# Recutting the setup, the table build, the engine split and the issue order of an eight-core hybrid block

### What is the reference?

```python
# 1. token mixer: x is (16, 192, 64, 2), complex coefficients per token (192) and state (64), length 512
dt = exp(log_dt); A = -exp(inv_A_real) + 1j * A_imag; dtA = A * dt
Cc = (B * C) * (exp(dtA) - 1) / A
h = 2 * einsum('chn,hnl->chl', Cc, exp(dtA[:, :, None] * arange(512))).real     # (16, 192, 512)
# 2. gated delta rule on layernorm(h): 16 heads, key 16, value 32, causal conv of 4 taps on q, k, v
q, k, v = silu(conv(q)), silu(conv(k)), silu(conv(v)); q, k = l2norm(q) * SCALE, l2norm(k)
g = -exp(A_log) * softplus(xn @ a_w.T + dt_bias); beta = 2 * sigmoid(xn @ b_w.T + ...)
# per token: S = S * exp(g); delta = (v - k S) * beta; S = S + k delta; o = q S
h = h + (rms(o) * silu(g_out)) @ o_w.T
# 3. feed-forward on layernorm(h), weights in 4-bit codes with a scale for each group of 128
gate, up = xn @ dequant(gate_up).T        # 2 x 1408 columns
y = (silu(gate) * up) @ dequant(down).T
h = h + y / sqrt(mean(y * y) + 1e-6)
```

### Which lines change?

Five things change together. (1) The setup is split into two ranges of width 64: chunk 0 alone first, and chunks 1 and 2 packed side by side on the partitions, done behind `rows_(0)`; ACT copies the second range's results out (`copies`). (2) A table level is made with one step instead of two, with coefficients for both new entries (`coefs`); the last level leaves its two terms apart, and PE adds them: four matmuls where there was one. (3) POOL loses the weight decoding and the v convolution, which go to DVE; it gets the roots of all norms instead (`pow`), and DVE loses `rsqrt`. The scales are read as float16, and the factor 64 moves into ACT's Silu and the epsilon of the last norm. (4) In chunk 0 all convolutions are products with diagonal matrices on PE, which ACT writes. (5) The pieces of all four orders are cut smaller, one output tile a piece on PE, and run chunk by chunk: chunk 2's `norms`, `spread`, `products` stand behind `down(0)` and `attend(1)`, and `output(c)` on DVE behind `down(c - 1)`.

```diff
-            def build(x):
-                for j, m in enumerate(LEVELS):
-                    for lo in (m, 2 * m):
-                        go(dve.tensor_tensor(m1, e[:, :, :, lo:lo + m], a, ALU.mult))
-                        go(dve.tensor_tensor(m2, e[:, :, :, lo - m:lo], b, ALU.mult))
-                        settle()
-                        i = dve.tensor_tensor(e[:, :, :, lo + m:lo + 2 * m], m1, m2, ALU.subtract)
+            def coefs(c):
+                dve.tensor_tensor(coef[:, :, 1, :, :, 1], coef[:, :, 0, :, :, 0], coef[:, :, 1, :, :, 0], ALU.mult)
+                dve.wait_ge(a_sq, c + 1)
+                dve.tensor_tensor(coef[:, :, 0, :, :, 1], coef[:, :, 0, :, :, 1], coef[:, :, 1, :, :, 0], ALU.add).then_inc(a_coef, 1)
+            def level(x, j):
+                full = [P, 2 * TP, 2, 2 * m]
+                if j < 2:
+                    go(dve.tensor_tensor(m1, high.unsqueeze(2).to_broadcast(full), one, ALU.mult))
+                    go(dve.tensor_tensor(m2, low.unsqueeze(2).to_broadcast(full), two, ALU.mult))
+                    settle()
+                    step(dve.tensor_tensor(e[:, :, 4 * m:8 * m].rearrange("p n (g x) -> p n g x", g=2), m1, m2, ALU.add))
+                else:
+                    dve.tensor_tensor(e[:, :, 4 * m:8 * m].rearrange("p n (g x) -> p n g x", g=2), high.unsqueeze(2).to_broadcast(full), one, ALU.mult)
...
+                    dve.tensor_tensor(late[:, half, :, 0:3:2, :].rearrange("p t k (g x) -> p t k g x", g=2), low, two, ALU.mult).then_inc(a_tab, 1)

             def build(x):                                  # PE
-                        i = pe.matmul(ps[32 * s:32 * s + 32, 0, col:col + NB], ..., start=True, stop=True)
+                        pe.matmul(out_[:, col:col + NB], left, right, start=True, stop=False)
+                        pe.matmul(out_[:, col + 16:col + NB], left, right_, start=False, stop=False)
+                        pe.matmul(out_[:, col + 16:col + NB], left_, right_, start=False, stop=False)
+                        i = pe.matmul(out_[:, col:col + NB], left_, right, start=False, stop=True)
+            def convolve(m):
+                i = product(ps[:, bank, (m % 4) * P:(m % 4 + 1) * P], lambda q: diag[TAPS * m + q], lambda q: cb[:, m, :, q:q + TC], TAPS)

-            def rsqrt(y, v, t):
+            def root(c, w):                                # POOL
+                pool.tensor_tensor(st[:, 9:10], st[:, 8:9], inverse_root, ALU.pow).then_inc(rooted, 1)
+                pool.wait_ge(rooted, c + 1)
+                pool.tensor_scalar(st[:, 11:12], st[:, 6:7], st[:, 9:10], -1.0, ALU.mult, ALU.mult).then_inc(ready, 1)

+            def scale(q, k):                               # DVE, all tiles; POOL had 14 of 27
+                dve.tensor_tensor(tile, codes, by, ALU.mult).then_inc(decoded, 1)
+            def diagonal(m):                               # ACT
+                for q in range(TAPS):
+                    i = act.activation(diag[TAPS * m + q], ident, ACT.Copy, scale=taps[:, m, q:q + 1])

# DVE, from the second range on and around the first chunk
+            drives(0)
...
+            rows_(0)
+            normalise(0)
+            steps(1)
+            phases(1)
+            radii(1)
+            fractions(1)
+            drives(1)
+            gates(0, 0)
+            gates(0, 1)
+            angles(1)
+            lead(1)
+            params(1)
# PE, after the first chunk's hidden tiles
+            project(2, 3)
+            ab(2)
...
+            values(2, 3)
+            down(0, 0)
...
+            down(0, 10)
+            attend(1, 0)
...
+            second(1)
+            opened(2, 0)
...
             norms(2)
-            spread(2)
+            spread(2, 0)
+            spread(2, 1)
             products(2)
-            down_first(0)
-            down(0)
-            attend(1)
-            second(1)
-            opened(2)
```

More of the change, by code:

```diff
@@ L57 @@
 UP_PIECES = 4
-UPW = FG // UP_PIECES
+UP_TILES = 3
+UPW = 2 * UP_TILES * P
+UP_COLS = [(UP_TILES * P * q, min(UP_TILES * P, FF - UP_TILES * P * q)) for q in range(UP_PIECES)]
 DOWN_TILES = 8
@@ L67 @@
 WEIGHTS = 3
+GROUPS = len(PAIRS)
+SUBS = [2 * w for _, w in PAIRS]
+SLOT = 48
+SPARE = 2 * TP * SLOT
+W0 = 896
 def program(nc, ins, out):
@@ L185, in program, with sp_order @@
         N_CONST, N_SET = 2, 2
-        def sp_order(load, weights_late, down):
+        N_DECODED = sum(TILES)
+        def sp_order(second_range, projections, opening, closing, load, down):
+            second_range()
             load(0)
+            projections()
+            opening()
             load(1)
-            weights_late()
-            for q in range(2, len(TILES)):
-                load(q)
+            closing()
+            load(2)
+            load(3)
+            load(4)
+            load(5)
+            load(6)
+            load(7)
+            load(8)
             down(0)
@@ new lines, in dve_order @@
+            angles(1)
+            lead(1)
+            params(1)
+            coefs(1)
+            level(2, 0)
+            level(2, 1)
+            level(2, 2)
+            unpack(0)
+            scale(0, 0)
+            scale(0, 1)
+            scale(0, 2)
+            scale(0, 3)
+            expand(0, 0)
+            expand(0, 1)
+            expand(0, 2)
+            relate(0, 0)
+            factors(0, 1)
+            invert(0, 0)
+            invert(0, 1)
+            invert(0, 2)
+            relate(0, 1)
@@ new lines, in dve_order @@
+            take_(1, 1, 1)
+            take_(1, 1, 2)
+            take_(1, 1, 3)
+            angles(2)
+            lead(2)
+            params(2)
+            coefs(2)
+            level(4, 0)
+            level(4, 1)
+            level(4, 2)
+            unpack(2)
+            scale(2, 0)
+            scale(2, 1)
+            scale(2, 2)
+            scale(2, 3)
+            unpack(3)
+            scale(3, 0)
+            scale(3, 1)
+            scale(3, 2)
+            scale(3, 3)
+            output(0, 0)
@@ L232, in dve_order @@
+            output(0, 1)
+            output(0, 2)
+            attend(0)
+            expand(1, 0)
+            expand(1, 1)
+            expand(1, 2)
+            relate(1, 0)
+            factors(1, 1)
+            invert(1, 0)
+            invert(1, 1)
+            invert(1, 2)
+            relate(1, 1)
+            factors(1, 0)
+            factors(1, 2)
+            level(5, 0)
+            level(5, 1)
+            level(5, 2)
             rows_(2)
             normalise(2)
-            codes(4)
@@ L235, in dve_order @@
[L235 to L241, removed]
+            unpack(4)
+            scale(4, 0)
+            scale(4, 1)
+            scale(4, 2)
+            scale(4, 3)
+            unpack(5)
+            scale(5, 0)
+            scale(5, 1)
+            scale(5, 2)
+            scale(5, 3)
+            unpack(6)
+            scale(6, 0)
+            unpack(7)
+            scale(7, 0)
@@ new lines, in dve_order @@
+            gates(2, 0)
+            gates(2, 1)
+            take_(2, 0, 1)
+            take_(2, 0, 2)
+            take_(2, 0, 3)
+            take_(2, 1, 1)
+            take_(2, 1, 2)
+            take_(2, 1, 3)
+            down(0)
+            output(1, 0)
+            output(1, 1)
+            output(1, 2)
+            attend(1)
+            expand(2, 0)
+            expand(2, 1)
+            expand(2, 2)
+            relate(2, 0)
+            factors(2, 1)
+            invert(2, 0)
+            invert(2, 1)
@@ new lines, in dve_order @@
+            invert(2, 2)
+            relate(2, 1)
+            factors(2, 0)
+            factors(2, 2)
+            hidden(1, 0)
+            residual(2, 0)
+            fade(2, 0)
+            advance(2, 0)
+            hidden(1, 1)
+            residual(2, 1)
+            fade(2, 1)
+            advance(2, 1)
+            hidden(1, 2)
+            residual(2, 2)
+            fade(2, 2)
+            advance(2, 2)
+            hidden(1, 3)
+            residual(2, 3)
+            fade(2, 3)
+            advance(2, 3)
@@ new lines, in dve_order, with pool_order @@
+            hidden(1, 4)
+            hidden(1, 5)
+            down(1)
+            output(2, 0)
+            output(2, 1)
+            output(2, 2)
+            attend(2)
+            hidden(2, 0)
+            hidden(2, 1)
+            hidden(2, 2)
+            hidden(2, 3)
+            hidden(2, 4)
+            hidden(2, 5)
+            down(2)
+        def pool_order(root, output, down):
+            root(0, 0)
+            root(1, 0)
+            output(0)
+            root(0, 1)
+            root(2, 0)
+            down(0)
+            output(1)
+            root(1, 1)
+            down(1)
+            output(2)
+            root(2, 1)
+            down(2)
@@ new lines, in act_order @@
```

(311 more changed lines are left out.)

1349 lines of the change are left out of this document (762 added, 587 removed).

### Where does the old version spend its time?

The page is one execution under the profiler, slowest core; times in us unless marked ns, Lnnn a source line. Parts: engine busy times, 40 slices in busy tenths (PEclk is TensorE's granted clock), DMA queues, the critical chain, the costliest instruction groups (busy, mean ns, idle before and its releaser), DMA issues. The chain is left out here.

```text
span 479.9 us, 8804 instructions; the slowest of 8 cores (475.2 to 479.9 us)
## 1 busy us (share of the span) xinstructions
PE 215.2 (45%) x3684; PEld 175.5 (37%) x3684; DVE 265.7 (55%) x689; ACT 105.6 (22%) x226; POOL 50.8 (11%) x39
## 2 busy tenths in 40 slices
PE   0000054162005660053000578792664888955992
PEld 0000054152004560032000477791521887524960
DVE  5999789819995449925797731142525611222102
ACT  2311133133101334151101230045401200202000
POOL 0000007303030000900034000005000000000000
PEclk9999999576555595557555598996697899975997
DMA  7920002001120000100003000000000000000000
GB/s 202 266 75 0 1 0 46 1 0 23 23 33 5 3 3 0 33 0 2 2 20 70 9 3 1 5 1 0 1 3 19 3 3 4 1 22 1 1 0 22
DMA packets 6967, 10.90 MB, mean 23 GB/s; under 512 B 2192, under 2 KB 3472, under 8 KB 6928
## 3 DMA queue, kind: packets, MB, share of 16 engines
q1 hardware_dynamic: 6928, 10.34, 9.0%
HBM read 9.55 MB, written 0.79 MB: 22 GB/s over the span
## 5 line engine op out<-in xcount | busy, mean ns | idle before, releaser
L1211 PE MATMUL ps<-x2T_sg,wgu 128*128 128x128 f32 x528 | 66.0, 288 | 1.7 <-ACT xT L1029 1.0
L1211 PEld LDWEIGHTS ps<-x2T_sg,wgu 128*128 128x128 f32 x528 | 64.0, 203 | 2.6 <-issue 1.2
L1222 PE MATMUL ps<-tab 128*32 128x32 f32 x384 | 6.4, 240 | 106.9 <-DVE tab L696 106.9
L906 DVE TENSOR_TENSOR hid<-x2T_sg,ps 128x256 f32<-128x256 f32 (+1 forms) x18 | 7.2, 399 | 68.3 <-ACT x2T_sg L1166 68.3
L1222 PEld LDWEIGHTS ps<-tab 128*32 128x32 f32 x384 | 5.6, 153 | 107.6 <-DVE tab L696 60.9
L925 POOL TENSOR_TENSOR wgu<-code,hid 128x704 f32<-128x704 fp8e4 x8 | 18.8, 2368 | 165.6 <-DVE code L726 165.6
L1206 PE MATMUL ps<-consts,xn 128*128 128x128 f32 x24 | 6.7, 435 | 56.5 <-ACT xn L1152 43.0
L1211 PE MATMUL ps<-xT,wqkv 128*128 128x128 f32 x192 | 27.3, 310 | 1.7 <-DVE hid L906 1.0
L1211 PEld LDWEIGHTS ps<-xT,wqkv 128*128 128x128 f32 x192 | 26.2, 223 | 2.3 <-ACT xT L1029 1.1
L1211 PE MATMUL ps<-xT,wg 128*128 128x128 f32 x96 | 17.9, 373 | 18.2 <-DVE arena L767 17.3
L1206 PEld LDWEIGHTS ps<-consts,xn 128*128 128x128 f32 x24 | 4.3, 217 | 59.2 <-ACT xn L1152 45.0
(11 more groups left out here) (209 smaller groups left out, 438.3 us busy)
## 6 DMA issues: line engine op xcount, KB each, us to landing
wqkv<-in_wqkv SPq DMA_DIRECT2D x1, 2048.0 KB, 12.5
code<-in_gup SPq DMA_DIRECT2D x8, 176.0 KB, 5.8
code<-in_dnp SPq DMA_DIRECT2D x5, 256.0 KB, 3.4
wg<-in_wg SPq DMA_DIRECT2D x1, 1024.0 KB, 13.9
wo<-in_wo SPq DMA_DIRECT2D x1, 1024.0 KB, 9.9
out<-htok SPq DMA_DIRECT2D x24, 32.0 KB, 1.7
x2T_sg<-in_gus SPq DMA_DIRECT2D x32, 22.0 KB, 5.4
arena<-in_x SPq DMA_DIRECT2D x1, 384.0 KB, 6.6
```

The source lines that it names most:

```text
L906: dve.tensor_tensor(hid[:, m:m + w, :].rearrange("p m r -> p (m r)"), sg[:, n % 2, 0:w * P], ps[:, 4 + n % 2, 2 * P:(2 + w) * P], ALU.mult ...
L1211: i = pe.matmul(dst, left(k), right(k), start=(k == 0), stop=(k == n - 1))
L1222: i = pe.matmul(ps[32 * s:32 * s + 32, 0, col:col + NB], e[:, 2:4].rearrange("p r e -> p (r e)"), e[:, 0:2].rearrange("p r e -> p (r e)"), ...
```

### How fast was the old version?

| what | value |
|---|---|
| median of 3 runs | 480.64 us (480.35 to 494.01) |
| profiled execution, span of the slowest core | 479.9 us |
| DVE busy | 265.7 us, 689 instructions |
| PE busy | 215.2 us, 3684 instructions |
| ACT busy | 105.6 us, 226 instructions |
| POOL busy | 50.8 us, 39 instructions |
| setup at width 192, on DVE | from 5.29 to 34.8 us |
| mean granted PE clock of the slowest core | 0.771 |

### What happened to the run time?

New time over old: 1.0581, so slower.

The change made the kernel slower: 508.3 us (506.51 to 509.09, 4 runs) against 480.5 us for the kernel before; the ratio is 1.0581, 95% interval 1.0555 to 1.0606. The ratio leaves out one slow run of the kernel before, at 494.01 us; nearly all of its runs beside the last two experiments were slow as well (median 494.09 us of 7), so those two are read from their traces. Every core is slower alike (spans of 502.3 to 507.3 us, 475.2 to 479.9 before), at the same mean granted clock of TensorE (0.772 on the slowest core, 0.771 before), so the added time is not a matter of the clock's mean.

The account below looks back on a forecast made before the run. DVE was taken to bound the kernel up to about 280 us, with PE leading later. A first-part gain of about 18 us less 3 us lost in the second gave 465 us, between 444 and 487.

Parts of the forecast that it names:

- DVE bounds the first part, and loses about 33 us of work there: Up to about 280 us: DVE is the bound and loses some 33 us of work before the feed-forward begins.
- PE's fourfold table products stay small: Table builds on PE: four products instead of one stay small, as 64 instructions took 1.08 us.
- Two new waits of 14 and 18 us in chunks 0 and 1: DVE idles 14 us in chunk 0 for ACT's diagonals and copies, 18 us in chunk 1 for attention through norms.
- Against them the old order had 24 us of idle time to lose: First part: some 24 us of the old order's own idle time could go, leaving a gain of about 18 us.
- The second part loses 3 us: From the feed-forward on: 0 to 5 us lost to later chunk 2 factors and outputs, small gains; 3 us lost in all.
- The order alone: Second part: chunk 2's factors and both outputs come later, expected to lose 0 to 5 us.
- The other gains: Second part: small gains from shorter roots, no separate size given.
- The way to the other side: Every chunk: plain order exposes both chains of PE, ACT and POOL, ending at 495 us; slower by over 2% had chance 0.22.

Follow-up runs that it names:

- the last two experiments: Kernel after with table products taking turns over PE's output groups, 503.97 us; kernel before with the plain order in its second half alone, 490.13 us.

### Why was the prediction wrong?

Main cause of the outcome: two costs of about 30 us each that together outweigh the work taken from DVE. With three of the four table products left out the changed kernel took 480.6 us instead of 508.3; with chunk 1's and chunk 2's preparation and the outputs moved back ahead of the feed-forward's `down` and the attention, 476.6 us, complete; with both, 448.2 us, where the kernel before took 480.5.

The prediction was 465 us; the time was 508.3, 43.3 us more and on the other side. The steps one by one. "The first part" is here what comes before the first recurrence step of chunk 1 on DVE, at 283.7 us before and 305.8 us after.

- *DVE bounds the first part, and loses about 33 us of work there.* The size is right: DVE was busy there for 211.0 us and now is for 177.2, 33.8 us less (over the whole kernel 265.7 and 224.5). But less work did not make the part shorter, since DVE's idle time in it rose from 72.7 to 128.6 us. Of the sources, POOL, which had slowed DVE's instructions, shows in the conv step, a mean of 542 ns before and 347 ns after.
- *PE's fourfold table products stay small.* **This step failed**, and it cost 27.7 of the 43.3 us. It took the old pace, 64 instructions in 1.08 us, and never asked what waits for a build. A build took 6.4 to 7.2 us: four times the instructions, and 30 ns each instead of about 13, because four products in a row now go into the same 32 rows of output. The Trainium skill, "TensorEngine Tiling (Array Packing)", section "Key Properties", says that different tiles can execute LdWeights and Matmul in parallel; the trace agrees, since with the four output groups taken in turn the pace was 13 ns an instruction. And a build is on the path: it stands between DVE's tables and DVE's rows, ahead of chunk 0's norms and of the first recurrence step. Five waits of DVE, 5.6, 8.2, 6.7, 7.4 and 8.4 us, were 0, 2.4, 1.6, 1.9 and 2.4 us without the three products, 27.9 us less in all. In the same way the shorter setup bought nothing: the first build started 8.5 us earlier (38.0 against 46.5 us), and the rows of chunk 0 started when they always had (57.2 against 57.6 us).
- *Two new waits of 14 and 18 us in chunks 0 and 1.* Right in size: 13.5 us for the second range's copies, 15.2 us for chunk 1's norms, and moving chunk 1's preparation back as well took 17.1 us off the time (from 493.7 to 476.6). The first has not quite the cause that was given, ACT's writing of the diagonal matrices: ACT had written the last of them at 81.5 us, and then stood 9.1 us for PE's product of the output gate, which it takes before the copies of 96.1 to 97.7 us.
- *Against them the old order had 24 us of idle time to lose, which leaves a gain of 18 us in the first part.* **This failed too.** The terms as they were written, 33 - 14 - 18 + 24, give 25 us and not 18. And the old idle time was not there to be gained: with three of the four products left out, DVE is idle in the first part for 102.6 us against 72.7 before, 29.9 us more, and the two new waits alone (13.2 and 15.3 us in that run) are 28.5. One old wait did shrink, that for ACT's softplus in the gates of chunks 0 and 1, from 13.8 to 4.5 us, but others came up in its place, among them 7.4 us for PE's product of the gates of chunk 1. So the first part was only 3.9 us shorter without the three products (279.8 us), and 22.1 us longer with them.
- *The second part loses 3 us.* It lost 5.3 us (201.5 against 196.2), which is near, but **by luck, from two mis-sized terms that offset each other**. The order alone, forecast at 0 to 5 us, cost 14.6: with chunk 2's preparation and the two outputs moved back the kernel took 493.7 us. The other gains, forecast as small, were about 11.6 us: this part took 184.6 us in that run. The prediction saw that `down` is freed from POOL's convolution, and it was: its last DVE step starts at 357.6 us against 357.95, although chunk 1 reached its recurrence 22.5 us later (308.0 against 285.5 us, second wait of its first step). But then chunk 2 pays it back: DVE waits 16.0 us for norms that now stand behind attention, the second transpose and opening, and its recurrence is 22.8 us late again (406.7 against 383.9 us). In the kernel before the same order would have cost less: put into its second half it moved the last norm by 7.8 us (479.2 against 471.4 us).
- *The way to the other side* was named, the chains laid bare by the plain order, ending at 495 us. That is half of what happened; the other half, PE's products on those chains, was ruled out a paragraph earlier.

In the profiled executions the miss is 42.4 us (507.3 against 464.9, which is 479.9 less the 15 us that were forecast): 26.0 us are the products, all in the first part (305.8 against 279.8); 14.1 us are the rest of the first part (18 forecast, 3.9 found without the products); 2.3 us are the second part.

What stays open: no run took back the waits of chunk 0's front (13.1 us for the copies were left in the fastest run), and none split the lost DVE work by its sources, merged levels, POOL and roots. Nor was the price of the roots on POOL tried: DVE's waits at the three outputs grew with them from 3.0 to 10.0 us.

### What carries over to other kernels?

Work taken from the busiest engine is worth nothing when it is handed to the engine that this one waits for next: before moving a term of a sum onto PE, find the wait that ends with it, and count the whole new duration there. The cost of a small matmul is its pace in its neighbourhood, not its count times the old mean: four products in a row into one group of output rows took 30 ns an instruction, taking turns over four groups about 13 ns. When an order of work is rewritten, look for each chunk's preparation chain and ask what runs beside it; here a pure change of order in the same complete kernel was worth 31.7 us, from 508.3 to 476.6. And a wait that the old order had is not gained by a new order until the trace shows that nothing else steps into its place.

### What did the runs show of the hardware?

POOL's `pow` grows with its width, though less than in proportion: over one column it took a mean of 0.59 us, over 16 columns 2.9 us, and DVE waited 3.3 us for it at each output where it had waited 0.6 to 1.2 us for ACT's logarithm and exponential. From the groups of POOL in the kernel after (line, operation, count, busy and mean):

```profile
L1394 POOL TENSOR_TENSOR arena<-arena,consts 128x16 f32<-128x16 f32 x3 | 8.7, 2909 | 0.2
L1384 POOL TENSOR_TENSOR stat<-stat,consts 128x1 f32<-128x1 f32 x6 | 3.5, 589 | 244.6 <-DVE stat L1170 244.6
```

In each build of 256 small matmuls at 13 ns each, a stand of 1.1 to 1.5 us comes after 149 to 251 of them, in which PE waits for no other engine; at 30 ns each the six builds together show one stand of 0.6 us. What PE lacks in it was not tried.

The time of these small matmuls did not follow the granted clock: 64 of them took 1.08 us where it was 1.00 and where it was 0.50 (kernel before), and 256 in turn over the groups took 5.1 us with their stand at 1.00 and 5.0 to 5.4 us at 0.50.
